# Expert routing with rows kept in token order and fetched by a slot-to-token list

## The edit

Rows go to `rows_dram` in token order, in eight plain stores by SyncE. A list from slot to token is made: each of the 32 choices (16 blocks, two experts) gives a one-hot of its slot (128 wide) and of its tile (39 wide); the product of both, summed over the choices on TensorE, with the tile one-hot scaled once by the partition and once by 128 times the block, gives the token number of each slot. GpSimd fetches each tile's 128 rows with that list. The clearing of `rows_dram` is gone; empty slots fetch token 0. The product `cw @ b2` is made for one block in each of the tiles 8 to 23, in the bank of the turned rows, and added behind the copy of the rows. The splits of late experts and the turned `b1` move ahead of the logits.

```diff
@@ -159,6 +159,8 @@
         iota8 = sb("iota8", [P, EXPERTS])
+        iota_row = sb("iota_row", [P, P])
+        iota_p = sb("iota_p", [P, 1])
@@ -364,10 +366,18 @@
         taken = [big[:, W_AT + C * k:W_AT + C * (k + 1)] for k in range(2 * B)]
-        xs = nc.dram_tensor("rows_dram", (TILES * P, ROW), BF16, kind="Internal").ap()
+        xs = nc.dram_tensor("rows_dram", (T, ROW), BF16, kind="Internal").ap()
         ys = nc.dram_tensor("results_dram", (TILES * P, C), F32, kind="Internal").ap()
         b1s = nc.dram_tensor("bias_dram", (2, EXPERTS * HT, P), BF16, kind="Internal").ap()
-        zero_row = big[:, 34560:34560 + ROW // 2].bitcast(BF16)
+        CHOICES = 2 * B
+        HOT = 8
+        slot_hot = big[:, X3_AT:X3_AT + CHOICES * P // 2].bitcast(BF16).rearrange("p (j n) -> p j n", j=CHOICES)
+        hot_words = CHOICES * TILES // 2
+        tile_hot_p = big[:, 4352:4352 + hot_words].bitcast(BF16).rearrange("p (j i) -> p j i", j=CHOICES)
+        tile_hot_t = big[:, X3_AT + 2048:X3_AT + 2048 + hot_words].bitcast(BF16).rearrange("p (j i) -> p j i", j=CHOICES)
+        place_tile, place_slot = temp(960, CHOICES), temp(992, CHOICES)
+        token_f, token_i = temp(1024, TILES), temp(1064, TILES).bitcast(I32)
+        FIRST_BIASED = 8
@@ -378,8 +388,13 @@
+        def m_bias_out(i):
+            return ps[0][:, 2 + i % 2, C:2 * C]
+
         def m_turned_hidden(half):
             return ps[1][:, half, 0:(4 - 2 * half) * P]
+
+        token_sums = ps[0][:, 0, 2 * P + 16:2 * P + 16 + 2 * TILES]
@@ -530,9 +545,6 @@
             load_spread("ff_pw", "f_pw")
-            sp.wait_ge(sem("m_zero"), 1)
-            sp.dma_start(xs.rearrange("(i p) n -> p i n", p=P),
-                         zero_row.unsqueeze(1).to_broadcast([P, TILES, ROW])).then_inc(sem("m_cleared"), 16)
             def load_expert(e, k):
@@ -570,17 +582,11 @@
-            def load_rows(i):
-                if i >= 4:
-                    sp.wait_ge(sem("m_turned"), i - 3)
-                sp.dma_start(e_row[i % 4], xs[i * P:(i + 1) * P, :]).then_inc(sem(f"m_row{i % 4}"), 16)
-
-            sp.wait_ge(sem("m_sent"), 16 * 2 * B)
-            for i in range(4):
-                load_rows(i)
+            for j in range(B // 2):
+                sp.wait_ge(sem("m_rows"), j + 1)
+                sp.dma_start(xs.rearrange("(b p) n -> p b n", p=P)[:, 2 * j:2 * j + 2, :],
+                             row_parts[:, 2 * j:2 * j + 2, :]).then_inc(sem("m_kept"), 16)
             for i in range(TILES):
-                if i + 4 < TILES:
-                    load_rows(i + 4)
                 sp.wait_ge(sem("m_y"), i + 1)
@@ -688,21 +695,21 @@
-            pool.wait_ge(sem("m_cleared"), 16)
             for n, e in enumerate(EARLY):
...
-            pool.wait_ge(sem("m_places"), 1)
-            for t in range(B):
-                if t % 2 == 0:
-                    pool.wait_ge(sem("m_rows"), t // 2 + 1)
-                for k in range(2):
-                    nc.gpsimd.indirect_dma_start(
-                        out=xs, out_offset=bass.IndirectOffsetOnAxis(ap=place_i[:, k, t:t + 1], axis=0),
-                        in_=row_parts[:, t, :], in_offset=None).then_inc(sem("m_sent"), 16)
+            pool.wait_ge(sem("m_kept"), 16 * (B // 2))
+            pool.wait_ge(sem("m_tokens"), 1)
+            for i in range(TILES):
+                if i >= 4:
+                    pool.wait_ge(sem("m_turned"), i - 3)
+                nc.gpsimd.indirect_dma_start(
+                    out=e_row[i % 4], out_offset=None, in_=xs,
+                    in_offset=bass.IndirectOffsetOnAxis(ap=token_i[:, i:i + 1], axis=0)).then_inc(
+                        sem(f"m_row{i % 4}"), 16)
             for k in range(4):
@@ -1070,9 +1077,11 @@
             for j in range(7):
+                if j == 6:
+                    pe.wait_ge(sem("b1_parts"), 2)
                 turn_back(j)
             pe.wait_ge(sem("m_ranks"), 1)
-            pe.wait_ge(sem("m_lists"), 5)
+            pe.wait_ge(sem("m_lists"), 6)
             nc.tensor.matmul(ps[0][:, 0, P:2 * P], below, ranks[0][:, 64:192], start=True, stop=False)
@@ -1080,23 +1089,28 @@
+            pe.wait_ge(sem("m_hot_p"), 1)
+            for j in range(CHOICES):
+                if j % HOT == 0:
+                    pe.wait_ge(sem("m_slot_hot"), j // HOT + 2)
+                for part, hot in enumerate((tile_hot_t, tile_hot_p)):
+                    last = nc.tensor.matmul(token_sums[:, part * TILES:(part + 1) * TILES], slot_hot[:, j, :], hot[:, j, :],
+                                            start=(j == 0), stop=(j == CHOICES - 1), skip_group_check=True)
+            last.then_inc(sem("m_found"), 1)
+
             pe.wait_ge(sem("moe_cw"), 1)
...
             last.then_inc(sem("moe_cwturned"), 1)
-            pe.wait_ge(sem("moe_cwT"), 1)
-            for t in range(B):
-                last = nc.tensor.matmul(ps[t // 8][:, t % 8 // 2, (t % 2) * C:(t % 2 + 1) * C],
-                                        cwT[:, t * P:(t + 1) * P], const("b2"), start=True, stop=True)
-                if t % 8 == 7:
-                    last.then_inc(sem("moe_bias2"), 1)
-
             def m_turn(i):
...
                     pe.wait_ge(sem("m_x"), i - 1)
+                t = i - FIRST_BIASED
+                if 0 <= t < B:
+                    nc.tensor.matmul(m_bias_out(i), cwT[:, t * P:(t + 1) * P], const("b2"), start=True, stop=True)
                 for c in range(3):
@@ -1140,8 +1154,9 @@
-            pe.wait_ge(sem("moe_b2_added"), 2)
+            pe.wait_ge(sem("moe_cwT"), 1)
             pe.wait_ge(sem("m_tiles"), 1)
+            pe.wait_ge(sem("m_tokens"), 1)
             pe.wait_ge(sem("w_early"), 7 * len(EARLY))
@@ -1566,17 +1581,20 @@
+            late_hi(0)
+            late_hi(1)
             for j in range(7):
...
             nc.scalar.activation(gw[:, :, 1:2], gw[:, :, 3:4], ACT.Exp).then_inc(sem("moe_gapexp"), 1)
+            late_hi(2)
             row_hi(7)
-            late_hi(0)
+            act.wait_ge(sem("m_tile_hot"), 1)
+            act.wait_ge(sem("m_lists"), 6)
+            nc.scalar.activation(tile_hot_p, tile_hot_t, ACT.Copy, scale=iota_p[:, 0:1]).then_inc(sem("m_hot_p"), 1)
             act.wait_ge(sem("moe_cwturned"), 1)
                                  ACT.Copy).then_inc(sem("moe_cwT"), 1)
-            late_hi(1)
-            late_hi(2)
@@ -1938,6 +1956,25 @@
             normalize_all("gate", x3)
+
+            def late_lo(n):
+                parts, down = w_stage[n % 2]
+                e = LATE[n]
+                dve.wait_ge(sem("w_late_hi"), n + 1)
+                dve.wait_ge(sem("w_zeros"), len(EARLY) + n + 1)
+                nc.vector.tensor_tensor(e_up(e, 3), parts[0], e_up(e, 0), ALU.subtract)
+                nc.vector.tensor_tensor(e_up(e, 4)[0:64, :], parts[1][0:64, :], e_up(e, 1)[0:64, :], ALU.subtract)
+                nc.vector.tensor_tensor(e_down(e)[:, :, C:2 * C], down, e_down(e)[:, :, 0:C], ALU.subtract).then_inc(
+                    sem("w_late"), 1)
+
+            dve.wait_ge(sem("b1_turned"), 1)
+            b1_rows = ps[1][0:EXPERTS * HT, 3, 0:P]
+            nc.vector.tensor_copy(b1_parts[:, 0, :], b1_rows).then_inc(sem("b1_parts"), 1)
+            dve.wait_ge(sem("b1_parts"), 1)
+            nc.vector.tensor_tensor(b1_parts[:, 1, :], b1_rows, b1_parts[:, 0, :], ALU.subtract).then_inc(
+                sem("b1_parts"), 1)
+            late_lo(0)
+            late_lo(1)
             dve.wait_ge(sem("gate_logits"), 1)
@@ -1997,6 +2034,26 @@
             nc.vector.tensor_copy(place_i, place_f).then_inc(sem("m_places"), 1)
+            flat_place = place_f.rearrange("p k b -> p (k b)")
+            link(nc.vector.tensor_scalar(place_tile, flat_place, 1.0 / P, -63.5 / P, ALU.mult, ALU.add))
+            link(nc.vector.tensor_scalar(place_tile, place_tile, ROUND, ROUND, ALU.add, ALU.subtract))
+            link(nc.vector.scalar_tensor_tensor(out=place_slot, in0=place_tile, scalar=-float(P), in1=flat_place,
+                                                op0=ALU.mult, op1=ALU.add))
+            nc.vector.tensor_tensor(tile_hot_t, iota_tiles.unsqueeze(1).to_broadcast([P, CHOICES, TILES]),
+                                    place_tile.unsqueeze(2).to_broadcast([P, CHOICES, TILES]), ALU.is_equal).then_inc(
+                                        sem("m_tile_hot"), 1)
+            for j in range(0, CHOICES, HOT):
+                nc.vector.tensor_tensor(slot_hot[:, j:j + HOT, :], iota_row[:, :].unsqueeze(1).to_broadcast([P, HOT, P]),
+                                        place_slot[:, j:j + HOT].unsqueeze(2).to_broadcast([P, HOT, P]),
+                                        ALU.is_equal).then_inc(sem("m_slot_hot"), 1)
+                if j == 0:
+                    dve.wait_ge(sem("m_hot_p"), 1)
+                    for k in range(2):
+                        last = nc.vector.scalar_tensor_tensor(
```

(52 more changed lines are left out.)

## The computation

```python
h2 = _ln(x, ln2_g, ln2_b).reshape(B * S, D)          # 2048 x 192
logits = h2 @ gate_w + gate_b                        # 8 experts
wts, sel = jax.lax.top_k(logits, 2)
wts = jax.nn.softmax(wts, axis=-1)
cw = (jax.nn.one_hot(sel, 8) * wts[..., None]).sum(axis=1)
res = 0
for e in range(8):
    he = gelu(h2 @ w1[e] + b1[e])                    # hidden 768
    res = res + cw[:, e:e + 1] * (he @ w2[e] + b2[e])
return x + res
```

## The kernel as it stood

| | |
|---|---|
| median of 3 runs | 1360.76 us (1355.76 to 1361.59) |
| profiled execution, its own time | 1361.55 us |
| its span | 1359.6 us |
| mean granted TensorE clock | 0.846 of full speed |
| busy: PE, PEld, DVE, ACT, POOL | 79%, 62%, 60%, 38%, 18% |
| logits ready on VectorE | 571.8 us |
| first tile turned, last expert result stored | 631 us, 793 us |
| PE busy, 605 to 620 us | 0.00 of 15 us, granted clock 0.50 |
| granted clock, 590 to 605 us | 0.50 |
| PE busy, 650 to 700 us (tiles) | 49.38 of 50 us, granted clock 1.00 |
| chain, first up product of two tiles in a row | 650.42, 654.28 us |
| chain, gathers of results | 793.88 to 835.30 us |

### One profiled run, no edit

The page is one execution under the profiler, slowest core; times in us unless marked ns, Lnnn a source line. Parts: engine busy times, 40 slices in busy tenths (PEclk is TensorE's granted clock), DMA queues, the critical chain, the costliest instruction groups (busy, mean ns, idle before and its releaser), DMA issues.

```text
span 1359.6 us, 41419 instructions
## 1 busy us (share of the span) xinstructions
PE 1071.8 (79%) x17997; PEld 845.8 (62%) x18016; DVE 816.1 (60%) x2112; ACT 514.6 (38%) x1073; POOL 249.6 (18%) x255
## 2 busy tenths in 40 slices
PE   6899999988999998744999921848898888876362
PEld 3566666665777776632777711737888888875231
DVE  4455565554777766461655435614777777766786
ACT  2344444435556653331444401422133442124281
POOL 3300000053300000063000045035323333000002
PEclk8899999998999999556999965957888787975676
DMA  7400000213100000131111111000000000000001
GB/s 221 149 26 25 25 25 26 77 54 106 54 2 2 2 2 2 53 109 58 51 51 54 48 58 45 1 1 4 4 4 4 4 4 4 4 3 2 0 0 47
DMA packets 33447, 47.83 MB, mean 35 GB/s; under 512 B 5283, under 2 KB 26230, under 8 KB 33142
## 3 DMA queue, kind: packets, MB, share of 16 engines
q1 hardware_dynamic: 30198, 38.89, 9.7%
q0 software_dynamic: 3072, 6.30, 1.5%
HBM read 32.76 MB, written 12.41 MB: 33 GB/s over the span
## 4 chain that ended last, share of the span: by engine, by line
PE 60%; DVE 17%; ACT 8%; POOL 7%; issue 4%; SPq 3%; DMA 2%; POOLq 0%; DVEq 0%; ACTq 0%
PE ps L1251 10%; PE ps L801 6%; PE ps L1113 5%; PE ps L1138 4%; PE ps L908 3%; PE ps L806 3%; PE ps L1021 2%; POOL rows_dram L703 2%; PE ps L999 2%; POOL big L711 2%; PE ps L822 2%; PE ps L1301 2%; PE ps L977 2%; PE ps L1124 2%; PE ps L926 2%
## 5 line engine op out<-in xcount | busy, mean ns | idle before, releaser
L1251 PE MATMUL ps<-big 128*128 128x32 bf16 x7680 | 215.7, 180 | 41.8 <-DVE big L2172 25.8
L1251 PEld LDWEIGHTS ps<-big 128*128 128x128 bf16 x7680 | 205.7, 99 | 52.3 <-DVE big L2172 29.2
L801 PE MATMUL ps<-big,consts 128*128 128x512 f32 x192 | 100.5, 650 | 13.9 <-DVE consts L1725 10.5
L1766 DVE TENSOR_REDUCE big<-ps 128x6 bf16<-128x1536 f32 x32 | 56.2, 1757 | 78.3 <-PE ps L822 78.3
L2160 DVE TENSOR_REDUCE big<-ps 128x24 f32<-128x48 f32 x160 | 32.7, 205 | 105.5 <-PE ps L1251 104.6
L724 POOL TENSOR_SCALAR_AFFINE_SELECT big<-big 128x1536 f32<-128x1536 f32 (+1 forms) x32 | 49.1, 1559 | 210.9 <-ACT big L1635 210.9
L1649 ACT ACTIVATE big<-big 128x128 f32<-128x128 f32 x192 | 57.0, 387 | 61.6 <-DVE big L2201 61.6
L1635 ACT ACTIVATE big<-ps,neg_reg 128x1536 bf16<-128x1536 f32 (+1 forms) x32 | 47.5, 1536 | 77.4 <-PE ps L1236 77.4
L1586 ACT ACTIVATE big<-ps 128x512 f32<-128x512 f32 x78 | 34.2, 488 | 107.6 <-PE ps L1113 107.6
L1888 DVE TENSOR_REDUCE big<-ps 128x12 bf16<-128x1536 f32 x32 | 56.2, 1756 | 22.6 <-PE ps L977 22.2
L1113 PE MATMUL ps<-big 128*128 x371 | 67.6, 330 | 1.8 <-DVE big L2052 0.9
(11 more groups left out here) (379 smaller groups left out, 2322.2 us busy)
## 6 DMA issues: line engine op xcount, KB each, us to landing
big<-x_dram SPq DMA_DIRECT2D x16, 384.0 KB, 3.4
rows_dram<-big SPq DMA_DIRECT2D x1, 3744.0 KB, 12.2
big<-rows_dram SPq DMA_DIRECT2D x39, 96.0 KB, 2.0
results_dram<-big SPq DMA_DIRECT2D x39, 96.0 KB, 1.6
big<-w_dram SPq DMA_DIRECT2D x12, 288.0 KB, 3.7
big<-w_dram SPq DMA_DIRECT2D x16, 192.0 KB, 3.7
consts<-packed_dram SPq DMA_DIRECT2D x1, 2443.0 KB, 11.6
big<-w_dram SPq DMA_DIRECT2D x4, 576.0 KB, 6.7
```

The lines of the kernel that those rows point to most:

```text
L801: last = nc.tensor.matmul(o, qk_weights(w, c, j), xT[:, c, :], start=(c == 0), stop=(c == 1))
L1251: last = nc.tensor.matmul(sums_wide(g, k), kernel_part(i, part)[:, at:at + P], x, start=(part == 0), stop=(part == 1), skip_group_check=True)
L1766: nc.vector.tensor_reduce(f_mx[u % 2].rearrange("p (r n) -> p r n", r=GROUPS)[:, :, 0:2], ps[0][:, 0:3, :].rearrange("p r (a k) -> p r a k ...
```

## Timing with the edit

Run time went down by 1.7%.

The changed kernel takes 1335.33 us (median of 4 runs, 1333.93 to 1336.03); the kernel before takes 1358.26 us beside it (4 runs, 1355.12 to 1361.59). The ratio is 0.9831, with a 95% interval of 0.9804 to 0.9858. The profiled execution took 1336.03 us, with a span of 1334.3 us and a mean granted clock of 0.859 of full speed; that of the kernel before had 1359.6 us and 0.846. The traced execution of the kernel before was the slowest of its four (1361.55 us), so the two spans lie 25.3 us apart and the medians 22.9.

What follows compares the result with a forecast made beforehand. The prediction took the wait for GpSimd's scatter, not arithmetic, to bound the kernel between gate and expert tiles, and TensorE to bound the tile loop. Sum: 1360.8 - 29 + 5 = 1337 us, range 1325 to 1350.

Steps and rivals of the forecast that it cites:

- The stretch between places and tiles: Between gate and expert tiles: with GpSimd's scatter off the chain, the tiles start about 29 us earlier, near 601.5 us.
- The bias products in the tile loop: In the tile loop, which TensorE bounds: 16 bias products at 0.3 us each give back 5 us in all.
- The way to the other side: In the tile loop: descriptor generation and VectorE disturb each other, 0.7 us per tile, 27 us lost, 1364 us; slower: 0.03.

## Review

### Why the prediction was right, and where two misses cancelled

The main cause of the gain: GpSimd's 32 scatter transfers, from the first issue at 582.7 us to the last landing at 628.3, stood between the finished places (each token's place in the list sorted by expert) and the first tile, and the change takes them off the chain. From places to the first turned tile it took 48.07 us before and 19.85 after, 28.2 less, against 25.3 in the whole span. With only half of the scatter in the kernel before, and nothing else altered, this stretch fell by 17.75 us and the kernel to 1336.58 us, from 1356.31. What held the tiles then were the bias products (`cw @ b2`) and the splits of the last experts' weights; the other 10.5 us needed those moved as well. The new order of the splits and of `b1` alone gave 1356.81 us against 1356.21.

**The stretch between places and tiles: right, 29 us forecast, 28.2 measured.** The step was that the tiles wait for the scatter in the kernel before, and for the turned and copied weights `cw` in the changed one. VectorE was forecast to have the token list 13.8 us behind the places (596 against 582.2); it took 13.5. That the tiles would wait for the turned and copied weights was not right in detail: they were ready at 594.5, the first gathered rows only for the turn at 595.65. The first gather waited for the store of the rows, until 590.6, and its issue took 3.01 us instead of 0.95. The forecast had the rows 3.5 us behind the list, where they took 6.3, and the weights 0.6 us later than they came; so the end was hit within a microsecond although the wait that ended last was another, which is in part luck.

**The bias products in the tile loop: right in kind, half the size.** The prediction took 0.3 us for each of 16 blocks, 5 us in all, from a row of 32 products that took 10.61 us in the kernel before, 0.33 each. This is the term that was mis-sized: the row has two instructions for each block, 32 for 16 blocks, so it gave 0.66 a block at half clock. In the loop, at full clock, it was 0.62 us a tile, 9.9 in all. Without the bias products and their additions the tiles went back to 3.92 us and the kernel to 1324.87 us. With the same products over 128 rows instead of 8 the tile took 4.28 us: 0.36 of the 0.62 us is the product itself, 0.26 is the weight load that could not run ahead when the rows changed from 128 to 8 and back.

**The clearing at the start: left out of the sum.** The prediction counted nothing for the 3,744 KB of zeros. In the kernel before they held SyncE's queue and kept the DMA engines busy, so that the third block of x was asked for 9.5 us later and came late, TensorE sat idle for 3.45 us at 47 us and did its next four products in 3.78 us instead of 1.98. Up to the gate, the products that score the experts, the changed kernel is 6.1 us earlier in the traces, and with the clearing alone put back the changed kernel took 1339.53 us instead of 1335.33.

**The sum.** Forecast: -29 + 5 = -24. Measured in the spans: -28.2 + 10.1 - 6.1 - 1.1 = -25.3. The last term holds what is left, gate to places and results to end. By the medians the whole change is -22.9. A cost that was taken 5 us too small and a gain of 4 to 6 us that was missed nearly cancel, and that they do is luck: without the second, the forecast would have been 2.5 us too low by the kernel with the clearing put back (1339.53 against 1337), and 5 by the terms of the traces.

**The way to the other side: no cost in the loop.** The prediction's strongest rival was that gathers and VectorE would disturb each other and lengthen each tile by 0.7 us. Without the bias products, but with all 39 gathers, the tiles took 3.92 us as before. Only the first gather, issued while VectorE split the last expert's weights, took 3.01 us.

### What to carry to other kernels

A long train of indirect transfers between two stages was worth replacing here by a list that is worked out on the compute engines, since the transfers that remain could be spread over the next stage, one to a tile. What stood in the shadow of the removed wait must be priced again: with half of the scatter gone, bias products and splits at once held the tiles instead, and moved into a loop that TensorE bounds, the products cost 9.9 us. A row of the profile counts instructions, not the program's products: divide its time by the blocks that it serves. And look at what a removed transfer delayed far away from where it was used.

### What the runs showed of the hardware

- A weight load waited 0.24 us when the product's rows changed from 128 to 8, and 0.23 when they changed back; with 128 rows throughout, it started ahead of the end of the products before it, at 627.04 us with a group whose products ran until 627.28. It is the change of rows that costs, not the 8 rows as such: in the kernel before, 32 loads of 8 rows, one behind the other, filled 10.10 of the 10.61 us of their products. So between products over 128 rows, one over 8 rows was dearer than one over 128. The Trainium skill says in "TensorE: Matmul & The Clock Gate", section "The mechanism", that weight loads overlap with running products only when their row group differs; earlier in that section it also lets a load into the background weight buffer run ahead. These runs don't bear out the "only": loads overlapped with the rows the same, and waited where the rows changed. The same page, section "LDWEIGHTS (loading the stationary operand)", says that a load takes the same time whatever the rows; the trace agrees, with 0.29 us for two loads of 8 rows and 0.30 for two of 128.
- The issue of an indirect transfer took 0.94 or 0.95 us on GpSimd for 34 of the 38 gathers behind the first, and 1.04 to 1.11 for the other four, in a tile loop where VectorE is busy half of the time, and 3.01 us for the one that began within VectorE's three splits. In all seven traces every issue of an indirect transfer that took more than 1.27 us lay beside such splits. These subtract one tensor in SBUF from another; no subtraction, addition or product of two tensors that VectorE does in the loop has both of them in SBUF. The Trainium skill, "SBUF — State Buffer", section "SBUF: two separate sides", says that GpSimd can't write descriptors while VectorE runs an instruction in a mode that takes two ports. The long issue beside the splits looks like that, but no run here shows in which mode the splits ran, or separates the ports from another cause.
- Behind a single transfer of 3,744 KB, issued in 0.39 us, the next one on the same queue took 7.90 us to issue instead of 0.85. A load of x eight issues behind it was issued 12.4 us behind the start of the large one; without the large one the same load was issued 4.2 us behind the first of the loads between. It then took 8.7 us to land instead of 7.0, with the DMA engines busy throughout.
